# The first pair of row blocks in eight plain products instead of seven Strassen products

## What was changed

The first pair's four output tiles are made with eight plain products of quarters instead of seven with sums. The weights' sums are made on VectorE beside and behind these products, in slots whose plain quarters are used up, and are wanted by the second pair's products only. The weights' split goes in halves of 128x1024 each, the upper-left quarter's load is cut in two, blocks 2 to 5 are loaded ahead of the first store, and the first pair's tiles are evacuated by ScalarE copies and stored in the order 0, 2, 1, 3. The buffer of one quarter moves from the output tile to a scratch tile that also holds the rows' sums. From the third pair on the order of work is as before; semaphore counts are renumbered (left out here).

```diff
--- before.py
+++ after.py
@@ -126,10 +126,22 @@
-    WSEQ = (0, 6, 1, 2, 3, 4, 5)
+
+    PLAIN_A = ((0, 0, 0), (1, 0, 1), (0, 1, 2), (1, 1, 5))
+    PLAIN_B = ((0, 0), (1, 3), (2, 2), (3, 6))
+    PLAIN = ((0, 0, A), (1, 0, C), (0, 1, B), (1, 1, D), (2, 2, A), (3, 2, C), (2, 3, B), (3, 3, D))
+    PLAIN_OUT = {0: 1, 2: 2, 1: 3, 3: 4}
+    T1_LOW, T2_LOW, T4_LOW, T3_LOW = 9, 10, 11, 12
...
@@ -144,12 +156,13 @@
-        sf = sb("sf", [P, 2, half, P])
+        scratch = sb("scratch", [P, 4, features])
+        sf = scratch[:, :2, :].rearrange("p a (c n) -> p a c n", c=half)
-        s1, u2 = sb("s1", [P, features]), sb("u2", [P, features])
+        s1, u2 = scratch[:, 2, :], scratch[:, 3, :]
...
         spare = xf[:, :, :, :].rearrange("p c j w -> p (c j w)")
-        b21 = out[:, :, :]
+        b21 = scratch[:, :, :]
-        b_from = (b11, b22, b21, b12, b11, b21, b22)
+        plain_b = (b11, b12, b21, b22)
+
+        def a_from(x):
+            i, j, _ = PLAIN_A[x]
+            return pair_raw[0][:, i, j * half:(j + 1) * half, :]
...
@@ -187,17 +204,19 @@
-                if tile == 0:
-                    sp.wait_ge(by_act, 2 * G + 2)
+                if G == 0:
+                    sp.wait_ge(plain_out, PLAIN_OUT[tile])
+                elif tile == 0:
+                    sp.wait_ge(by_act, 2 * (G - 1) + 2)
                 else:
-                    sp.wait_ge(by_dve, 5 * G + {3: 3, 2: 4, 1: 5}[tile])
+                    sp.wait_ge(by_dve, 5 * (G - 1) + {3: 3, 2: 4, 1: 5}[tile])
...
@@ -206,17 +225,25 @@
             load_block(0)
             load_block(1)
             sp.dma_start(b12, wv_v[:, :half, :]).then_inc(b_landed[1], 16)
-            sp.dma_start(b21, wk_v[:, half:, :]).then_inc(b_landed[2], 16)
-            t = RAW
-            for G in range(NG):
+            sp.dma_start(b22, wv_v[:, half:, :]).then_inc(b_landed[3], 16)
+            for t in range(RAW, 6):
+                load_block(t)
+            store(0, 0)
+            store(0, 2)
+            load_block(6)
+            store(0, 1)
+            load_block(7)
+            store(0, 3)
+            t = 8
+            for G in range(1, NG):
                 for i in range(7):
                     p = 7 * G + i
-                    while t < NB and (t < 4 or turn_slot(t - RAW) <= p) and p >= (0 if t < 4 else 5):
+                    while t < NB and turn_slot(t - RAW) <= p:
                         load_block(t)
                         t += 1
-                    if i == 0 and G > 0:
+                    if i == 0 and G > 1:
...
@@ -256,25 +283,39 @@
-            for G in range(NG):
+            for m, (x, y, b) in enumerate(PLAIN):
+                pe.wait_ge(s_low, x + 1)
+                for c in range(half):
+                    if c in (0, 2) and m in (0, 2, 4, 6):
+                        pe.wait_ge(b_low, 2 * y + c // 2 + 1)
+                    for a, e in PAIRS:
+                        last = pe.matmul(bank[:, b, :], so[:, PLAIN_A[x][2], a, c, :], wo[PLAIN_B[y][1]][:, e, c, :],
+                                         start=(m < 4 and c == 0 and (a, e) == PAIRS[0]),
+                                         stop=(m >= 4 and c == half - 1 and (a, e) == PAIRS[-1]))
+                last.then_inc(prod, 1)
+                for t in {1: (2, 3), 5: (4,), 6: (5,)}.get(m, ()):
+                    turn(t)
+            for G in range(1, NG):
                 for i in range(7):
                     p = 7 * G + i
-                    pe.wait_ge(s_low, p + 1)
...
                     last.then_inc(prod, 1)
-                    if p == 0:
-                        turn(2)
-                        turn(3)
...
@@ -294,25 +332,38 @@
-            def high_b(i):
-                if i in (0, 6, 2):
-                    act.wait_ge(b_landed[{0: 0, 6: 3, 2: 2}[i]], 16)
-                else:
-                    act.wait_ge(t_made, {3: 1, 1: 2, 4: 3, 5: 4}[i])
-                act.activation(wo[i][:, 0], b_from[i], ACT.Copy).then_inc(b_high, 1)
+            def high_a(x):
+                act.wait_ge(filled, PLAIN_A[x][0] + 1)
+                act.activation(so[:, PLAIN_A[x][2], 0], a_from(x), ACT.Copy).then_inc(s_high, 1)
+
+            def high_plain(y, h):
+                if h == 0 or y == 0:
+                    act.wait_ge(b_landed[y if h == 0 else 4], 16)
+                at = slice(2 * h, 2 * h + 2)
+                act.activation(wo[PLAIN_B[y][1]][:, 0, at, :], plain_b[y][:, at, :], ACT.Copy).then_inc(b_high, 1)
+
+            def high_t(slot, made, source):
+                act.wait_ge(t_made, made)
+                act.activation(wo[slot][:, 0], source, ACT.Copy).then_inc(b_high, 1)
+
+            def evacuate_plain(tile):
+                act.wait_ge(prod, {0: 5, 2: 6, 1: 7, 3: 8}[tile])
+                act.activation(out[:, tile, :], bank[:, tile, :], ACT.Copy).then_inc(plain_out, 1)
...
@@ -337,14 +388,35 @@
-            act.dma_start(b11, wk_v[:, :half, :]).then_inc(b_landed[0], 16)
-            act.dma_start(b22, wv_v[:, half:, :]).then_inc(b_landed[3], 16)
+            act.dma_start(b11[:, :2, :], wk_v[:, :2, :]).then_inc(b_landed[0], 16)
+            act.dma_start(b11[:, 2:, :], wk_v[:, 2:half, :]).then_inc(b_landed[4], 16)
+            act.dma_start(b21, wk_v[:, half:, :]).then_inc(b_landed[2], 16)
             fill(0)
+            high_a(0)
+            high_plain(0, 0)
+            high_plain(0, 1)
             fill(1)
-            for k, i in enumerate(WSEQ):
-                high_s(0, k)
-                high_b(i)
-            for G in range(NG):
+            for y in range(1, 4):
+                high_a(y)
+                high_plain(y, 0)
+                high_plain(y, 1)
+            fill(2)
+            fill(3)
+            act.wait_ge(prod, 4)
+            high_t(3, 1, b12)
+            high_t(1, 2, b22)
+            evacuate_plain(0)
+            high_t(5, 3, b21)
+            high_s(1, 0)
+            evacuate_plain(2)
+            fill(4)
+            evacuate_plain(1)
+            fill(5)
+            high_s(1, 1)
+            evacuate_plain(3)
+            high_s(1, 2)
+            high_t(4, 4, b11)
+            for G in range(1, NG):
...
+                        if G == 1:
+                            for k in (3, 4, 5, 6):
+                                high_s(1, k)
...
             def sum_b(n):
                 if n == 0:
-                    dve.wait_ge(b_landed[0], 16)
-                    dve.wait_ge(b_landed[1], 16)
+                    dve.wait_ge(b_low, 4)
                     last = dve.tensor_tensor(b12, b12, b11, ALU.subtract)
                 elif n == 1:
                     dve.wait_ge(t_made, 1)
-                    dve.wait_ge(b_low, 2)
+                    dve.wait_ge(b_low, 8)
                     last = dve.tensor_tensor(b22, b22, b12, ALU.subtract)
                 elif n == 2:
                     dve.wait_ge(t_made, 2)
+                    last = dve.tensor_tensor(b21, b21, b22, ALU.subtract)
+                else:
                     last = dve.tensor_tensor(b11, b22, b11, ALU.subtract)
-                else:
-                    dve.wait_ge(b_low, 4)
-                    last = dve.tensor_tensor(b21, b21, b22, ALU.subtract)
                 last.then_inc(t_made, 1)
...
@@ -483,43 +567,70 @@
-            first_sums(0)
-            for k in range(7):
-                low_s(0, k)
-                low_b(k)
-                if k in (0, 1, 2, 3):
-                    sum_b(k)
-                if k == 1:
-                    last_sum(0)
-            for G in range(NG):
...
+            low_a(0)
+            low_plain(0, 0)
+            low_plain(0, 1)
+            for y in range(1, 4):
+                low_a(y)
+                low_plain(y, 0)
+                low_plain(y, 1)
+            sum_b(0)
+            sum_b(1)
+            low_t(3, T1_LOW, b12)
+            sum_b(2)
+            low_t(1, T2_LOW, b22)
+            low_s(1, 0)
+            low_t(5, T4_LOW, b21)
+            first_sums(1)
+            low_s(1, 1)
+            low_s(1, 2)
+            sum_b(3)
+            last_sum(1)
+            low_s(1, 3)
+            first_half_sum(1)
+            low_t(4, T3_LOW, b11)
+            for i in (4, 5, 6):
+                low_s(1, i)
+            first_sums(2)
+            evacuate(1, 4)
+            low_s(2, 0)
+            low_s(2, 1)
+            last_sum(2)
+            evacuate(1, 5)
+            low_s(2, 2)
+            low_s(2, 3)
+            evacuate(1, 6)
+            for i in (4, 5, 6):
+                low_s(2, i)
+            for G in range(2, NG):
```

More of the change, by code:

```diff
@@ L128, in keyvals, with product_done, parts_done @@
     turns = [[t for t in range(4, NB) if turn_slot(t) == p] for p in range(7 * NG)]
-    WSEQ = (0, 6, 1, 2, 3, 4, 5)
+    PLAIN_A = ((0, 0, 0), (1, 0, 1), (0, 1, 2), (1, 1, 5))
[3 more added lines that the diff above has]
+    T1_LOW, T2_LOW, T4_LOW, T3_LOW = 9, 10, 11, 12
+    def product_done(G, i):
+        return 7 * G + i + 2
+    def parts_done(G, i):
+        return 7 * G + i - 2
```

(134 more changed lines are left out.)

## What the kernel has to compute

```python
hidden_states = jnp.concatenate([context, latents], axis=1)   # 16 x (361 + 100) rows, 1024 wide
k = (hidden_states @ Wk).reshape(b, kv_len, N_KV_HEADS, HEAD_DIM)   # Wk, Wv: 1024 x 512
v = (hidden_states @ Wv).reshape(b, kv_len, N_KV_HEADS, HEAD_DIM)
```

## Where the time went without the edit

| what | before |
|---|---|
| time, median of 3 (all three) | 3487.83 us (3487.83, 3493.45, 3487.05) |
| span of the profiled execution (its own time is given only as this span) | 3488.7 us |
| TensorE matmuls busy | 3352.9 us, 96% |
| VectorE busy | 2282.5 us, 65% |
| ScalarE busy | 1590.2 us, 46% |
| TensorE busy in 0 to 20, 20 to 40, 40 to 60, 60 to 80 us | 5.05, 10.86, 11.06, 20.00 us |
| granted TensorE clock in the same four stretches (1.00 is full speed) | 1.00, 0.82, 0.67, 1.00 |
| VectorE busy in the same four stretches | 6.06, 19.09, 11.61, 10.33 us |

### One profiled run, no edit

One profiled execution on the slowest core, in us unless ns is written; L12 is line 12 of the kernel. 1 busy time (PEld: TensorE's weight loads), 2 busy tenths in 40 slices (PEclk: granted clock), 3 DMA queues, 4 the chain that ended last, 5 costly groups with the idle time before them and its releaser, 6 DMA issues. The chain is left out here.

```text
span 3488.7 us, 52899 instructions
## 1 busy us (share of the span) xinstructions
PE 3352.9 (96%) x18226; PEld 2984.3 (86%) x18226; DVE 2282.5 (65%) x3857; ACT 1590.2 (46%) x3332; POOL 1025.1 (29%) x1220
## 2 busy tenths in 40 slices
PE   6999999999999899999999899999978999999998
PEld 5888888899999899999999778778868999987777
DVE  5555567776766577777777533343347999967776
ACT  4333344343433477777777522232256666621120
POOL 0000000000000477777777110000013445436544
PEclk8999999999999999999999999999999999999999
DMA  3333333454444344343343554454435887789888
GB/s 118 106 103 97 105 97 96 108 141 123 114 120 125 104 115 113 113 113 100 106 111 93 173 132 121 147 162 120 115 120 187 287 301 273 284 314 349 285 284 313
DMA packets 490422, 556.80 MB, mean 160 GB/s; under 512 B 174276, under 2 KB 370372, under 8 KB 490212
## 3 DMA queue, kind: packets, MB, share of 16 engines
q1 hardware_dynamic: 438308, 368.12, 35.8%
q0 software_dynamic: 50848, 183.92, 15.1%
q10 hardware_dynamic: 1056, 2.10, 0.2%
HBM read 440.86 MB, written 113.18 MB: 159 GB/s over the span
## 5 line engine op out<-in xcount | busy, mean ns | idle before, releaser
L2263 PE MATMUL wo_acc<-wo_w,wo_l 128*128 128x512 f32 (+1 forms) x2496 | 575.3, 392 | 20.2 <-DVE wo_l L2213 20.1
L2263 PEld LDWEIGHTS wo_acc<-wo_w,wo_l 128*128 128x128 f32 (+1 forms) x2496 | 460.7, 185 | 134.7 <-DVE wo_w L2237 20.2
L281 PE MATMUL kv_bank<-kv_wo,operands 128*128 128x512 f32 x2088 | 498.2, 395 | 9.5 <-DVE kv_wo L387 5.2
L281 PEld LDWEIGHTS kv_bank<-kv_wo,operands 128*128 128x128 f32 x2088 | 391.2, 190 | 90.0 <-issue 10.4
L731 PE MATMUL pr_bank<-pr_xo,operands 128*128 128x400 f32 x2304 | 434.4, 348 | 10.1 <-DVE pr_out L858 6.4
L731 PEld LDWEIGHTS pr_bank<-pr_xo,operands 128*128 128x128 f32 x2304 | 424.8, 191 | 12.9 <-issue 11.3
L1798 PE MATMUL hid_acc<-x1t,hid_w 128*128 128x304 f32 x2688 | 400.7, 305 | 12.3 <-DVE hid_w L1914 11.8
L1798 PEld LDWEIGHTS hid_acc<-x1t,hid_w 128*128 128x128 f32 x2688 | 382.6, 191 | 14.8 <-DVE hid_w L1914 6.6
L2538 PE MATMUL w_acc<-w_w,w_l 128*128 128x512 f32 (+1 forms) x1680 | 384.7, 391 | 8.8 <-DVE w_l L2487 5.2
L2538 PEld LDWEIGHTS w_acc<-w_w,w_l 128*128 128x128 f32 (+1 forms) x1680 | 306.9, 183 | 86.3 <-DVE w_l L2487 5.2
L2213 DVE TENSOR_TENSOR wo_l<-wo_l_raw,wo_l 128x512 fp32r<-128x512 f32 (+1 forms) x208 | 139.2, 672 | 343.3 <-ACT wo_l L2186 343.3
(11 more groups left out here) (232 smaller groups left out, 5281.7 us busy)
## 6 DMA issues: line engine op xcount, KB each, us to landing
wo_l_raw<-o_scratch SPq DMA_DIRECT2D x192, 256.0 KB, 2.9
pair_raw<-in_L_xattn_Wq_dram SPq DMA_DIRECT2D x64, 512.0 KB, 5.9
q_scratch<-pr_out SPq DMA_DIRECT2D x128, 200.0 KB, 2.7
o_scratch<-o_stage SPq DMA_DIRECT2D x64, 400.0 KB, 3.7
q_raw<-q_scratch SPq DMA_DIRECT2D x64, 384.0 KB, 3.1
stage<-in_ctx_dram SPq DMA_DIRECT2D x45, 512.0 KB, 4.0
h_scratch<-c_raw SPq DMA_DIRECT2D x28, 608.0 KB
wo_w_raw<-in_L_xattn_Wo_dram SPq DMA_DIRECT2D x16, 1024.0 KB, 7.5
```

The lines of the kernel that those rows point to most:

```text
L281: last = pe.matmul(bank[:, BANK[i], :], so[:, i, a, c, :], wo[i][:, e, c, :], start=(not opened and c == 0 and (a, e) == PAIRS[0]), stop=( ...
L2263: last = pe.matmul(acc[p][:rows, :], l[j % 2][:, a, k, :rows], w[:, c, m * per + k, :], start=(m == 0 and k == 0 and (a, c) == PAIRS[0]), ...
```

## Forecast, written ahead of the run

The prediction took TensorE to be starved in the first pairs by sums, copies and a late load, and to bound the kernel from the third pair on. It took 24 us from 3488, giving 3464 us, 8 in 10 between 3457 and 3474.

## Timing with the edit

New time over old: 0.9938, so faster.

| what | before | after |
|---|---|---|
| time, median of 5 (range) | 3493.45 us (3487.05 to 3494.3) | 3467.24 us (3465.65 to 3480.95) |
| ratio, 95% interval | | 0.9938 [0.9923, 0.9953] |
| span of the profiled execution | 3488.7 us | 3465.7 us (its own time 3467.63) |
| start of the second pair's products | 67.66 us | 40.44 us |
| start of the third pair's products | 88.52 us | 64.08 us |

The kernel became 0.62% faster: 0.0062 of 3493.45 us is 21.7 us by the ratio; the two profiled spans differ by 23.0 us, the two medians by 26.2 us. The median before is of the first three runs and two more, and lies above that of the first three.

A forecast was written before the change was run, and what follows sets the result against it.

The forecast's parts named there:

- each product waited for a weights' sum, a copy and a difference in turn: First pair before the change: each product waits for a weights' sum, a ScalarE copy (1.89 us) and a VectorE difference (2.29 us).
- The first product begins near 13 us, and seven more with four turnings bring the first pair's end to about 40 us: First pair: half quarter split by 13 us, first product 4.8 us, seven at 2.75, four turnings of 1 us, end about 40.
- The eighth product costs 2.8 us: First pair: one product is added beside the seven before, at 2.8 us.
- The second pair's third product waits some 3 us for a copy that ScalarE makes behind the last weights' copy: Second pair: first bank's copy, queued behind the last weights' copy, comes about 48 us; some 3 us idle.
- The second pair ends near 63.5 us, some 25 us go: Start of the third pair: about 63.5 us instead of 88.52, some 25 us won if no slow products come back.
- Slow products may come back and cost 2 to 4 us of that: First two pairs: with one or two products at 4.8 us, only 21 to 23 of some 25 us go.
- The kernel comes out slower if VectorE's queue brings the old waits back in the second pair: Second pair, strongest contrary case: late operands, products at 4.8 us, eighth product pure addition, 3492 us; slower given 0.02.
- The shift lasts to the end, 24 us: From the third pair on: order unchanged and TensorE bound, so the shift of 24 us should last to the end.
- The time, 3464 us: Whole kernel: 3488 - 24 = 3464 us, 8 in 10 between 3457 and 3474; faster by over 0.2% given 0.94.

## Review

### Why the prediction was right, and by how much it was off

The main cause of the 0.62% is that the first pair's products no longer wait for sums of the weights. The third pair's products began at 64.08 us instead of 88.52, 24.44 us sooner: with the change the first pair took 28.00 us instead of 48.78 and began 6.44 us sooner, and the second pair took 2.78 us more. With the plain products and the loads of blocks 4 and 5 put back behind the first store, 20.49 of the 24.44 us were kept, 15.63 of them in the first pair itself and 6.32 by its earlier begin, less 1.46 in the second pair; with those loads moved ahead in the kernel before, and nothing else, 8.94 us were won.

The prediction says that before, each product waited for a weights' sum, a copy and a difference in turn. That is too much: by the code four of the seven products used a sum of the weights. The second was one of them and waited 5.16 us for its difference. The third, whose weights are a plain quarter, met the sums in ScalarE's queue: it waited 4.30 us for the copy of the first bank, and ScalarE made that copy behind one of a weights' sum, for which it had waited 2.21 us.

- *The first product begins near 13 us, and seven more with four turnings bring the first pair's end to about 40 us.* Measured: 12.44 and 40.44 us. The forecast's own terms (13 + 4.8 + 7 x 2.75 + 4) add up to 41 us and not to 40, so the close hit is in part luck: the first product began 0.56 us before the 13. The forecast counted one slow product of 4.8 us and one of 2.75; the first two took 7.52 us together, and the four turnings 3.83.
- *The eighth product costs 2.8 us.* At 2.7 to 2.8 us from one product to the next it does, and it is repaid: before, seven products with four turnings took 30.7 us without their three waits (48.78 - 5.16 - 4.30 - 8.63), since the first three ran at 4.8, 5.5 and 4.3 us; now eight with four turnings take 28.0.
- *The second pair's third product waits some 3 us for a copy that ScalarE makes behind the last weights' copy.* Measured: 2.51 us. With the copy of the last weights' sum put behind that of the first bank the wait was gone and the third pair began 2.9 us sooner.
- *The second pair ends near 63.5 us, some 25 us go.* Measured: 64.08 us, 24.44 us sooner than before.
- *Slow products may come back and cost 2 to 4 us of that.* They did not: the granted clock was 1.00 from 20 to 100 us. With the loads of blocks 4 and 5 put back behind the first store, one did (4.48 us after a wait of 3.44 us).
- *The kernel comes out slower if VectorE's queue brings the old waits back in the second pair.* It did not come to that, but the queue is tight: 6.9 us more work on VectorE in the first 25 us made the third pair 4.8 us later.
- *The shift lasts to the end, 24 us.* By the two spans it was 23.0 us, by the ratio 21.7 and by the two medians 26.2, so the times alone don't settle it. In the two traces the term was a little too large. The shift is 24.5 us at the last product of keys and values (647.9 to 623.4 us) and 24.5 at the hidden layer's first matmul (2596.4 to 2571.9), but 22.0 at the first of the product behind it (3091.4 to 3069.4). From its first to its last such matmul the hidden layer took 489.2 us before and 491.4 after, and 486.9 to 490.5 in the four other variants run, with the same code in all six; so the 2 us are within that stage's own scatter, as far as six traces tell.
- *The time, 3464 us.* It was 3467.24. The base of 3488 us was the median of three runs; with two more it is 3493.45, and 13 further runs gave 3492.07, so the base was 4 to 5 us low; from 3493.45 us the forecast shift of 24 us gives 3469. The times bear out a shift of 22 to 26 us and nothing finer; the starts of the products tell more.

No run takes apart the 6.44 us earlier start of the first product. Three things changed there at once: the first quarter's load is cut in two, its split goes in halves, and the first operand needs block 0 only. By the two traces, ScalarE had copied out the blocks that the first operand waited for at 9.43 us (block 0) instead of 13.87 us (blocks 0 and 1), which is 4.44 us; from there to the first product it took 3.01 us instead of 5.01, with a copy and a difference of half the size in front of it, which is 2.00 us. So this part of the gain is mostly one of order, and whether it could have been had with the seven products was not tried. VectorE's two halves took 2.36 us together against 2.29 for the whole. The Trainium skill (VectorE: DVE Perf Modes, the section on the TRN2 errata) puts an fp32 addition of two tensors at (N + 151)/0.96 ns for N elements per partition, which is 2.29 us for 2048 and 0.69 for 512; the traces show 2.29 and 0.69 us for differences of these sizes.

### What to carry to other kernels

A scheme that saves multiplications by sums can lose at the start, where the sums themselves are on the path and the matrix engine has nothing else to do: there it can be worth letting the first items go the plain way and making the sums beside them. Then look at what the freed engine runs into next, as here a copy queued behind work that nobody waited for yet; putting that work behind the copy in ScalarE's queue brought the third pair forward by another 2.9 us. In a chain like this the gains of removing two waits do not add (20.49 and 8.94 gave 24.44), so measure each alone before believing either.

### What the runs showed of the hardware

A wait cost more than its length, and not always. After 3.44 us of waiting for a block that was loaded late a product of 12 matmuls took 4.48 us. With three more differences of 2.29 us on VectorE, three products in a row came behind waits of 0.42, 2.13 and 2.71 us, and the third of them took 4.33 us. After a single wait of 2.51 us, in the changed kernel, a product took 3.00. The granted clock from 37.0 to 42.3 us, over the first of these slow products, and from 52.0 to 56.4 us, over the second, was 0.68, a mean between its two levels of 2.4 GHz (1.00) and 1.2 GHz; from 48.5 to 51.5 us, over the product that was not slow, it was 1.00. In the kernel before, a product that came behind a wait of 5.16 us took 5.46 us, and the granted clock from 30.5 to 36.1 us was 0.50, the lower level throughout. The Trainium skill (TensorE: Matmul & The Clock Gate, "What's actually happening") says that the engine's clock is gated down by default and that activity releases it; the traces agree, as products run at about 2.7 us apart once TensorE is kept at work.

The granted clock of the first 20 us reads 1.00 in all these profiles, although 8 transposes take 1.97 us there and 1.03 later; in the kernel before it reads 1.00 from 18.8 to 24.0 us too, where the first product takes 4.77 us. At the start of a profile the duration of like instructions tells more than the clock column.
